# A small language model on one core: router maxima and indices of three groups moved into the scan, gates from the difference of the two best logits, the count for spare rows moved behind the first expert tile

### What does this kernel compute?

```python
h = tok(x, embedding)
h = h + attn(layernorm(h), ...)          # conv, scan over time, gate, projection
x_flat = layernorm(h).reshape(2048, 256)
router_logits = x_flat @ router_w.T                      # 2048 x 8
router_probs = jax.nn.softmax(router_logits, axis=-1)
top_k_probs, top_k_idx = jax.lax.top_k(router_probs, 2)
top_k_probs = top_k_probs / (top_k_probs.sum(axis=-1, keepdims=True) + 1e-08)
cw = (jax.nn.one_hot(top_k_idx, 8) * top_k_probs[..., None]).sum(axis=1)
for e in range(8):
    output = output + cw[:, e:e+1] * (new_gelu(x_flat @ w1[e].T + b1[e]) @ w2[e].T + b2[e])
return h + output
```

### What does the change do?

Buffers `top8` and `idx8` leave the large shared buffer and get their own place. The maxima and the indices of groups 0 to 2 are taken within the scan of the next group, behind its scans 54 and 56; those of group 3 stay behind the last scan. The gates are computed as 1/sum and exp(second - first)/sum, normalised as before, instead of picking both exponentials with the masks. The 8 products for the spare rows go behind `up(0, 0)` on TensorE, and what VectorE does with them goes behind `bias_up(0)`; they write bank 2 and no longer bank 7.

```diff
+    TOP_AT, TOP_INDEX_AT = 54, 56
...
+        top8 = sb("top8", [P, SEQS, 8])
+        idx8 = sb("idx8", [P, SEQS, 8], U32)
...
-        taken_ps = psum[7]
+        taken_ps = psum[2]
...
             act.wait_ge(s["shifted"], 1)
             nc.scalar.activation(ex, ex, ACT.Exp).then_inc(s["expo_ready"], 1)
+            act.wait_ge(s["shifted"], 2)
+            nc.scalar.activation(ex2, ex2, ACT.Exp).then_inc(s["expo_ready"], 1)
...
+            def tops(g):
+                dve.wait_ge(s["logits_read"], 2 * g + 2)
+                for i in range(g * GT, g * GT + GT):
+                    nc.vector.max(top8[:, i, :], lg[:, i, :]).then_inc(s["topped"], 1)
+
+            def top_indices(g):
+                dve.wait_ge(s["topped"], g * GT + GT)
+                for i in range(g * GT, g * GT + GT):
+                    chain.then(nc.vector.max_index(idx8[:, i, :], top8[:, i, :], lg[:, i, :]))
+
...
+                    if g > 0 and v == TOP_AT:
+                        tops(g - 1)
+                    if g > 0 and v == TOP_INDEX_AT:
+                        top_indices(g - 1)
...
-            dve.wait_ge(s["logits_read"], 2 * NG)
-            for i in range(SEQS):
-                chain.then(nc.vector.max(top8[:, i, :], lg[:, i, :]))
-            chain.settle()
+            tops(NG - 1)
+            dve.wait_ge(s["topped"], SEQS)
             nc.vector.tensor_tensor(ex, lg[:, :, :], top8[:, :, 0:1].broadcast_to([P, SEQS, E]),
                                     ALU.subtract).then_inc(s["shifted"], 1)
-            for i in range(SEQS):
-                chain.then(nc.vector.max_index(idx8[:, i, :], top8[:, i, :], lg[:, i, :]))
+            top_indices(NG - 1)
+            nc.vector.tensor_tensor(ex2, top8[:, :, 1], top8[:, :, 0], ALU.subtract).then_inc(s["shifted"], 1)
...
-            dve.wait_ge(s["expo_ready"], 1)
+            dve.wait_ge(s["expo_ready"], 2)
             chain.then(nc.vector.reduce_sum(ssum, ex, AX_X))
-            for j in range(TOPK):
-                chain.then(nc.vector.tensor_tensor(picked[:, j, :, :], oh[:, j, :, :], ex, ALU.mult))
             chain.settle()
             chain.then(nc.vector.reciprocal(rsum, ssum))
-            for j in range(TOPK):
-                chain.then(nc.vector.reduce_sum(pk[:, j, :], picked[:, j, :, :], AX_X))
-            chain.settle()
-            for j in range(TOPK):
-                chain.then(nc.vector.tensor_tensor(pk[:, j, :], pk[:, j, :], rsum, ALU.mult))
-            chain.settle()
-            chain.then(nc.vector.tensor_tensor(pden, pk[:, 0, :], pk[:, 1, :], ALU.add))
+            chain.settle()
+            chain.then(nc.vector.tensor_tensor(pk2, ex2, rsum, ALU.mult))
+            chain.settle()
+            chain.then(nc.vector.tensor_tensor(pden, rsum, pk2, ALU.add))
...
-            for j in range(TOPK):
-                chain.then(nc.vector.tensor_tensor(gate[:, j, :], pk[:, j, :], pden, ALU.mult))
+            for j, p in enumerate((rsum, pk2)):
+                chain.then(nc.vector.tensor_tensor(gate[:, j, :], p, pden, ALU.mult))
...
-            dve.wait_ge(s["taken_counted"], 1)
-            chain.then(nc.vector.tensor_tensor(after, taken_ps[:, 0:E], in_last, ALU.subtract))
...
             dve.wait_ge(s["bias_in"], 32)
             bias_up(0)
             dve.wait_ge(x_in[0], 16)
             from_index(2, 0)
+            dve.wait_ge(s["taken_counted"], 1)
+            chain.then(nc.vector.tensor_tensor(after, taken_ps[:, 0:E], in_last, ALU.subtract))
...
-            for e in range(E):
-                pe.wait_ge(s["taken_ready"], e + 1)
-                ins = mm(taken_ps[:, e:e + 1], hot_b[:, e, :], ones[:, 0:1])
-            ins.then_inc(s["taken_counted"], 1)
             pe.wait_ge(s["lists_ready"], 1)
...
             turn_x(0, 0, 0)
             up(0, 0)
+            for e in range(E):
+                pe.wait_ge(s["taken_ready"], e + 1)
+                ins = mm(taken_ps[:, e:e + 1], hot_b[:, e, :], ones[:, 0:1])
+            ins.then_inc(s["taken_counted"], 1)
             turn_x(1, 1, 0)
```

More of the change, by code:

```diff
@@ L228, in tower_kernel @@
         to_add = carve(TOPK * SEQS, 3, TILES)
-        top8 = carve(SEQS, 8)
-        idx8 = carve(SEQS, 8).bitcast(U32)
         ex = carve(SEQS, E)
+        ex2 = carve(SEQS)
         ssum = carve(SEQS)
         rsum = carve(SEQS)
-        pk = carve(TOPK, SEQS)
+        pk2 = carve(SEQS)
         pden = carve(SEQS)
@@ L282, in tower_kernel @@
             g_used y_even_out y_odd_out yT_ready skip_set yg_ready mix_ready h2_ready var3_ready rstd3_ready
-            x2_ready x2_stored h2_stored x2_turned x2T_ready logits_ready logits_read shifted
+            x2_ready x2_stored h2_stored x2_turned x2T_ready logits_ready logits_read topped shifted
             expo_ready hot_ready
@@ L1199, in _ @@
                                                ALU.is_equal))
+            dve.wait_ge(s["bias_in"], 32)
+            bias_up(0)
+            dve.wait_ge(x_in[0], 16)
+            from_index(2, 0)
             dve.wait_ge(s["taken_counted"], 1)
@@ L1213, in _ @@
             dve.sem_inc(s["spares_ready"], 1)
[L1214 to L1217, removed]
             with dve.Fori(0, (TILES - 3) // 2) as m:
```

### What did one profiled run look like?

The page is one execution under the profiler, slowest core; times in us unless marked ns, Lnnn a source line. Parts: engine busy times, 40 slices in busy tenths (PEclk is TensorE's granted clock), DMA queues, the critical chain, the costliest instruction groups (busy, mean ns, idle before and its releaser), DMA issues.

```text
span 824.7 us, 14820 instructions
## 1 busy us (share of the span) xinstructions
PE 726.5 (88%) x4834; PEld 622.7 (76%) x4835; DVE 533.0 (65%) x875; ACT 551.6 (67%) x831; POOL 484.7 (59%) x305
## 2 busy tenths in 40 slices
PE   0999985888899989998899873799999999999994
PEld 0444444787789877987799763699999999999993
DVE  3776558998999889998999849533333333333331
ACT  1469878999999999999999710444444444444430
POOL 7636403999999999999999900123333333333322
PEclk9999985999999999999999995899999999999998
DMA  7200010111211234115423307067222222221221
GB/s 137 51 2 2 2 41 9 57 52 40 65 50 47 67 137 150 52 40 154 154 52 103 128 5 202 20 186 191 33 33 36 38 38 38 38 31 33 38 32 20
DMA packets 45677, 53.65 MB, mean 65 GB/s; under 512 B 15376, under 2 KB 33168, under 8 KB 45504
## 3 DMA queue, kind: packets, MB, share of 16 engines
q1 hardware_dynamic: 37376, 40.74, 16.3%
q0 software_dynamic: 8256, 12.33, 9.2%
HBM read 43.61 MB, written 9.44 MB: 64 GB/s over the span
## 4 chain that ended last, share of the span: by engine, by line
PE 66%; ACT 22%; DVE 7%; POOL 2%; issue 2%; DMA 1%; POOLq 0%; DVEq 0%; ACTq 0%
PE bank L1236 51%; ACT arena L696 9%; ACT arena L702 9%; PE bank L1319 7%; PE bank L1331 5%; PE bank L1495 1%; DVE arena L962 1%; POOL rows_sb L506 1%; POOL arena L522 1%; PE bank L1340 1%; DVE arena L898 1%; DMA h_res<-in_embedding,id_u 0%; ACT arena L629 0%; PE bank L1245 0%; DVE hT L962 0%
## 5 line engine op out<-in xcount | busy, mean ns | idle before, releaser
L962 DVE TENSOR_TENSOR_SCAN arena<-arena,bank 128x512 f32<-128x512 f32 x170 | 199.1, 1205 | 9.5 <-POOL g_own L506 2.5
L1319 PE MATMUL bank<-ident,arena 128*128 128x128 f32 x1024 | 161.2, 282 | 27.6 <-ACT arena L696 18.9
L696 ACT ACTIVATE arena<-arena 128x512 f32<-128x512 f32 x256 | 181.5, 711 | 5.3 <-PE bank L1319 4.5
L702 ACT ACTIVATE arena<-arena 128x508 f32<-128x508 f32 x256 | 180.2, 706 | 3.3 <-DVE arena L955 3.3
L554 POOL DMA_INDIRECT out<-rows_sb,to_u x39 | 61.9, 1587 | 174.2 <-DVE from_u L1151 87.6
L1319 PEld LDWEIGHTS bank<-ident,arena 128*128 128x128 f32 x1024 | 121.9, 145 | 50.4 <-issue 22.1
L1236 PEld LDWEIGHTS bank<-xT,arena 128*128 128x128 f32 x1248 | 147.5, 194 | 4.8 <-ACT hT L797 1.9
L1236 PE MATMUL bank<-xT,arena 128*128 128x128 f32 x1248 | 148.0, 278 | 2.2 <-ACT xT L784 2.2
L506 POOL TENSOR_TENSOR rows_sb<-hT,c_bc 128x1024 f32<-128x1024 f32 x43 | 102.0, 2373 | 42.0 <-DVE hT L962 40.1
L962 DVE TENSOR_TENSOR_SCAN hT<-arena,bank 128x512 f32<-128x512 f32 x86 | 101.2, 1203 | 7.0 <-POOL rows_sb L506 2.3
L506 POOL TENSOR_TENSOR g_own<-arena,c_bc 128x1024 f32<-128x1024 f32 x43 | 102.0, 2373 | 5.3 <-DVE arena L962 3.7
(11 more groups left out here) (195 smaller groups left out, 1028.9 us busy)
## 6 DMA issues: line engine op xcount, KB each, us to landing
c_bc<-c_rows SPq DMA_DIRECT2D x64, 256.0 KB, 3.1
arena<-in_w SPq DMA_DIRECT2D x16, 1024.0 KB, 6.7
expert_in<-hact SPq DMA_DIRECT2D x4, 512.0 KB, 4.4
out<-h_res SPq DMA_DIRECT2D x4, 512.0 KB, 5.2
arena<-in_w_in SPq DMA_DIRECT2D x1, 1024.0 KB, 5.3
h_res<-in_b SPq DMA_DIRECT2D x1, 1024.0 KB, 9.5
rows_sb<-expert_in,from_u POOLq DMA_INDIRECT x39, 2.8
out<-rows_sb,to_u POOLq DMA_INDIRECT x39, 3.8
```

Source lines behind the costliest of these rows:

```text
L696: nc.scalar.activation(wT[:, q % WSL, j, :], dtuT[:, j, :], ACT.Copy, scale=bT[:, j, q:q + 1]).then_inc(s["wT_ready"], 1)
L702: nc.scalar.activation(seqs(decay[u % ASL])[:, :, 1:L], seqs(dt_sb[:, g, d, :])[:, :, 1:L], ACT.Exp, scale=a_sb[:, d, n:n + 1]).then_inc(s ...
L962: nc.vector.tensor_tensor_scan(h_buf[u % HSL], decay[u % ASL], dbt_ps[u % DSL][:, :], 0.0, ALU.mult, ALU.add).then_inc(s["scan_ready"], 1)
L1319: ins = nc.tensor.transpose(dbt_ps[u % DSL][:, bass.ts(j, P)], wT[:, q % WSL, j, bass.ts(d, P)], ident[:, :])
```

### How long did it take before?

| what | value |
|---|---|
| time of three runs | 826.67, 827.25, 829.53 us |
| time of the profiled execution, and its span | 826.44 us, 824.7 us |
| busy in the span: PE, DVE, ACT, POOL | 88%, 65%, 67%, 59% |
| scan stage, us from the span's start | to about 471 |
| end of the last group | to 492.9 |
| routing on DVE, from first maximum to the lists | 493.1 to 519.4 |
| first gather of a tile: start on POOL | 520.4, landing 2.7 to 3.5 us after issue |
| first product with expert weights | 525.9 |

### Did it help?

Change in run time: -0.33%.

The changed kernel takes 823.88 us (median of 22 runs) against 826.80 us of the kernel before (22 runs). The ratio is 0.9967, with a 95% interval from 0.9958 to 0.9976: faster by 2.0 to 3.5 us. It is one of the slower executions of the changed kernel (820.56 to 826.02 us), and the profile shows where it lost time.

What follows compares the result with a forecast made beforehand. Between last scan and first expert tile, one serial VectorE chain was taken as the bound. Routing 3.2 us earlier less 0.5 us in the scan, exchange about zero, gave 2.7 us; predicted 824.4 us, range 822.6 to 826.4 us.

Steps and rivals of the forecast that it cites:

- last step: Spare-row products moved from ahead of the first gathered tile to behind the first expert product: an exchange of about zero.
- A quarter of the maxima and indices stays, 2.5 us leave: VectorE chain after the last scan: maxima of 1.20 us and indices of 2.19 us keep a quarter; 0.90 + 1.64 us leave.
- The gates lose 0.8 us, and the counts are not waited for: Mask sum to count copy, 2.8 us: dropped products and sums save some 0.8 us; the rest still covers TensorE's counts.
- The scan pays 0.5 us for 3 x 1.1 us of added work: VectorE in the scan: three times 1.1 us added, charged 0.5 us; third group may pay, earlier ones meet gaps.
- The feared case: Scan bound by VectorE at all three places pays 3.3 us, moved products 2.5 us: near 829.8 us; slower by over 0.3%: 0.05.
- the clock's rise: TensorE during the first expert tile: a shift of when the clock rises can move the sum a microsecond either way.
- The first tile gained more than forecast: First gathered tile's turn at 524.68: without 2.46 us of spare-row products ahead, it starts perhaps 0.5 to 1 us earlier.
- The second tile paid less than forecast: Second turn, behind the first expert product: delayed about 2 us, more than half absorbed by the existing 1.67 us copy wait.

### Why was the prediction right?

The forecast was 824.4 us, 2.85 us below the 827.25 us of before (its own sum of 2.7 us would give 824.55 us); measured were 823.88 against 826.80 us, ratio 0.9967 (0.9958 to 0.9976). **The main cause is the shorter serial chain on VectorE between the last logits and the lists of the expert tiles.** From the last group's maxima to the first tile's index it took 26.30 us before and 23.07 us after. With the chain shortened and the products for spare rows left where they were, the kernel took 823.44 us, a ratio of 0.9958 (0.9944 to 0.9973); with those products moved and the chain left as it was, 0.9984 (0.9974 to 0.9995). That the forecast hit the time to half a microsecond is in part luck, as its last step shows.

1. *A quarter of the maxima and indices stays, 2.5 us leave.* Right: 1.20 and 2.19 us became 0.39 and 0.56 us, 2.44 us less. What the forecast did not see is that the twelve maxima needed no place in the scan. VectorE idles 4.3 us before the last logits. With all maxima behind the last scan but each waiting only for its own group, twelve ran in that idle time (0.90 us at 489.80, the last four at 492.77), and the routing took 24.69 us. The index operations alone are what the scan's work took off the chain, 24.69 - 23.07 = 1.62 us. The device time does not confirm this part. With the maxima and indices back behind the last scan and all else as changed the kernel took 824.12 us, ratio 0.9959 (0.9943 to 0.9975), no more than the changed kernel; with the spare-row products also put back it took 824.70 us against 823.44 us. In both traces with late maxima and indices the router's products ran at full clock (2.01 us, against 3.17 to 3.52 us in the six other traces), which gives back 1.4 us ahead of the chain. Whether the place of this work brings that about or chance does was not tried.

2. *The gates lose 0.8 us, and the counts are not waited for.* Right: from the mask sum to the count copy 2.80 us became 1.98 us. With the old gates put back the same stretch took 2.80 us again, 0.82 us more; the device time of that kernel, 824.89 us against 823.88 and 825.17 us in two series of the changed kernel, is too coarse to show it. The Trainium skill, page "VectorE: DVE Perf Modes", section "The TRN2 errata — SBUF-src ops pay a fixed extra latency per instruction", gives the duration of an f32 `tensor_tensor` add as (N + 151) / 0.96 ns for N elements a partition. The trace agrees for the products here: 174 ns with 16 elements a partition, 291 ns with 128. With eight times the elements an operation takes not even twice as long, so dropping whole steps saves more than making them small.

3. *The scan pays 0.5 us for 3 x 1.1 us of added work, and pays it in the third group, as the earlier ones meet gaps.* Right in the cost and in its place (the third group's work lies in the scan of the fourth and last); the work itself was put too high. Four maxima and four indices lengthened the distance between scans by about 0.27 and 0.54 us, so 0.8 us a group and not 1.1 us. The last group, from its first to its last scan, took 82.24 to 82.26 us in the four traces with the work in it and 81.73 to 81.75 us in the four without: 0.51 us. The second and third took 86.04 to 86.09 us with and without it, because VectorE waited up to 1.2 us for GpSimd at these places. In the last group the scans before the change started 1.11 to 1.23 us apart and behind the added work 1.11 to 1.12 us apart, which made up for 0.3 of its 0.8 us. The feared case, in which the scan pays all 3.3 us, did not come.

4. *Moving the products for spare rows is an exchange of about zero, with the clock's rise good for a microsecond either way.* This is the step that failed in its parts, although its sum was harmless. The first tile gained more than forecast: its products began 5.08 us after the index instead of 6.50 us, 1.42 us and not 0.5 to 1 us, of which 0.15 us is the clock (its turn took 0.52 and not 0.67 us). The forecast took the tile's gather to have landed only shortly before the turn; without the products ahead of it the turn started 3.99 us after the index and not 5.26 us, so it had been held up for 1.27 us. The second tile paid less than forecast: from the end of the first tile's products to its own start it was 1.89 us and became 2.52 us, 0.63 us more. That is a gain of 0.8 us. What was missed is that the clock can fall a second time. In the changed kernel's trace the first tile's products took 6.62 us and not 6.01 us, because the clock rose 5.8 us after their start and not 4.6 us, and the second's took 5.46 us and not 3.83 us, because the granted clock went from full back to half (2.4 to 1.2 GHz) at about 531.6. So this execution lost 0.61 + 1.63 - 0.79 = 1.45 us from index to third tile (23.19 against 21.74 us). This, with a first scan that came 0.5 us later, is why the profiled spans differ by 0.8 us only: 0.54 front, 0.48 scan, -0.04 group end, -3.23 routing and +1.45 start make -0.80 us.

The second fall is not in every execution. With the products in the new place, three traces have it (5.46, 5.37 and 5.46 us) and two don't (3.83 us both). Those two took 20.00 and 20.51 us from index to third tile, less than the 21.7 us of the three traces with the products in the old place, none of which has it. In the three, the clock rose 5.2 to 5.9 us after the start of the first tile's products, near their end; in the two it rose 2.9 and 3.4 us after it. In all five PE then did the eight one-column products (1.84 us), one turn of 0.4 us, and paused 0.56 us. The five traces with the products in the new place took 21.9 us from index to third tile in the mean, and the three with them in the old place 21.7 us. So the exchange was about zero as forecast, but as the mean of two pictures that lie 2.3 to 3.2 us apart, and that is the luck in the number. The Trainium skill, page "TensorE: Matmul & The Clock Gate", section "Part 1: The HAM clock gate (the "warmup" mystery)", says that the number of products that run cold differs between runs of one kernel. The traces agree: the first tile's products took 6.62 and 6.31 us in two traces of the changed kernel, and from 5.19 to 6.63 us in all five with this order on TensorE.

What stays open is how often each picture comes, and so what the move is worth. The traces show single executions. By the times the move gained 0.4 to 2.1 us when made alone, and with the shortened chain it gained nothing that shows: ratios 0.9967 and 0.9978 with it, 0.9958 without. Which work brings the clock down there, the one-column products or the pause, wasn't tried.

### What carries over to other kernels?

Between two stages that both keep TensorE busy, a chain of small dependent operations is time in which TensorE mostly waits (its shortening by 3.23 us in the trace was worth 3.5 us of device time by itself), and what can be done for finished groups in the stage before costs only what its engine's gaps don't hold: three times 0.8 us of work cost 0.5 us there, all of it in the group where the engine had no gap. Before moving it, look whether the chain only waits too early for too much: maxima that wait each for its own group fill the idle time before the last input for nothing. And judge a reorder on TensorE behind a pause by several executions, as its clock can decide it either way by more than the reorder itself.

### What was not expected of the hardware?

- The granted clock fell back to half behind the first tile although TensorE paused only 0.56 us there (products of one column and a turn stood before the pause). The kernel before held full clock through a pause of 1.67 us. It cost 1.6 us, the second tile's products taking 5.46 us and not 3.83 us.
- The same router products took 3.17 to 3.52 us in six traces and 2.01 us in two: in the two the granted clock stayed full through them, in the six it fell to half by their first half microsecond. Differences like these between traces (up to 1.5 us there, 1.4 us in the first tile, 1.6 us in the second) are nearly as large in sum as the spread between executions of one kernel (820.36 to 825.84 us with maxima and indices late, 821.60 to 827.89 us with both put back). That the clock makes most of this spread is likely and not shown, as each execution but the traced one left only its time and its mean clock; the five fastest of the changed kernel and of the one with late maxima, 820.36 to 821.30 us, were granted 0.961 and the others 0.955 to 0.959. Effects of 1 us are hidden by it in the medians of ten runs.
